# Feed-forward of an audio tower: tile products in four portions, convolution in three steps, gate exponential ahead of the scores

## The edit

The tile stage starts one step earlier (TL from 7 to 6), and its fifteen products are spread as 4, 4, 4 and 3 over the four steps of a group, where it was five in each of three steps; the tiles alternate between their two PSUM banks across groups as well. The three convolution instructions of a group go to three successive VectorE steps. The exponential of the gates is placed before the exponentials of the scores in ScalarE's step, where it was last. The feed-forward begins with the attention's step 64, where it was 63 (EARLY from 1 to 0).

```diff
-EARLY = 1
+EARLY = 0
...
-    ZS, ZT, VS, TL, TA, CV, LG, SC, PT, MX, OT, OA = 1, 2, 6, 7, 8, 9, 10, 12, 13, 14, 14, FFN_SKEW
+    ZS, ZT, VS, TL, TA, CV, LG, SC, PT, MX, OT, OA = 1, 2, 6, 6, 8, 9, 10, 12, 13, 14, 14, FFN_SKEW
...
-            n = (j - TL) % 4
-            if n < 3 and there(b, BATCH):
+            s = (j - TL) % 4
+            if there(b, BATCH):
                 u, c = (j - TL) % 8 // 4, groups(i, j, TL)
                 if opening(b):
                     pe.wait_ge(att_a["eq"], 2 * BATCH)
-                if isinstance(b, int):
-                    pe.wait_ge(d["zT"], 4 * c + 4)
-                if due(3 * c + n - 1):
-                    pe.wait_ge(a["tile"], 3 * c + n - 1)
-                for k, (x, w, r) in enumerate(PASSES):
-                    last = nc.tensor.matmul(B_TILE[n % 2][:, 0:G * SP], w[:, r, n * 128:(n + 1) * 128],
+                for q in range(4 * s, min(4 * s + 4, 15)):
+                    n, (x, w, r) = q // 5, PASSES[q % 5]
+                    if q == 0:
+                        pe.wait_ge(d["zT"], 4 * c + 4)
+                    if q % 5 == 0 and due(3 * c + n - 1):
+                        pe.wait_ge(a["tile"], 3 * c + n - 1)
+                    last = nc.tensor.matmul(B_TILE[(n + u) % 2][:, 0:G * SP], w[:, r, n * 128:(n + 1) * 128],
                                             zpart(x, u).rearrange("p b s -> p (b s)"),
-                                            start=(k == 0), stop=(k == len(PASSES) - 1))
-                last.then_inc(p["tile"], 1)
+                                            start=(q % 5 == 0), stop=(q % 5 == 4))
+                    if q % 5 == 4:
+                        last.then_inc(p["tile"], 1)
...
-                src = B_TILE[n % 2][:, 0:G * SP].rearrange("p (b s) -> p b s", b=G)[:, :, 0:S]
+                src = B_TILE[(n + u) % 2][:, 0:G * SP].rearrange("p (b s) -> p b s", b=G)[:, :, 0:S]
...
+            b = t - LG - 2
+            if (j - LG - 2) % 4 == 0 and there(b, BATCH):
+                act.wait_ge(g["shift"], groups(i, j, LG + 2) + 1)
+                nc.scalar.activation(gexp[:, :, :], gexp[:, :, :], ACT.Exp).then_inc(a["gexp"], 1)
             b = t - SC
...
-            b = t - LG - 2
-            if (j - LG - 2) % 4 == 0 and there(b, BATCH):
-                act.wait_ge(g["shift"], groups(i, j, LG + 2) + 1)
-                nc.scalar.activation(gexp[:, :, :], gexp[:, :, :], ACT.Exp).then_inc(a["gexp"], 1)
...
-            b = t - CV
-            if (j - CV) % 4 == 0 and there(b, BATCH):
+            b, n = t - CV, (j - CV) % 4
+            if n < 3 and there(b, BATCH):
                 u, c = (j - CV) % 8 // 4, groups(i, j, CV)
                 x, y = q0[u][:, :, :], q0c[u][0:HD, :, :]
-                dve.wait_ge(a["tile"], 3 * c + 1)
-                nc.vector.tensor_scalar(y, x[:, :, 1:S + 1], f_cw[:, 1:2], f_cbs[:, 0:1], ALU.mult, ALU.add)\
-                    .then_inc(d["conv"], 1)
-                dve.wait_ge(d["conv"], 3 * c + 1)
-                nc.vector.scalar_tensor_tensor(y, x[:, :, 0:S], f_cw[:, 0:1], y,
-                                               ALU.mult, ALU.add).then_inc(d["conv"], 1)
-                dve.wait_ge(d["conv"], 3 * c + 2)
-                nc.vector.scalar_tensor_tensor(y, x[:, :, 2:S + 2], f_cw[:, 2:3], y,
-                                               ALU.mult, ALU.add).then_inc(d["conv"], 1)
+                if n == 0:
+                    dve.wait_ge(a["tile"], 3 * c + 1)
+                    nc.vector.tensor_scalar(y, x[:, :, 1:S + 1], f_cw[:, 1:2], f_cbs[:, 0:1], ALU.mult, ALU.add)\
+                        .then_inc(d["conv"], 1)
+                else:
+                    dve.wait_ge(d["conv"], 3 * c + n)
+                    nc.vector.scalar_tensor_tensor(y, x[:, :, 2 * n - 2:2 * n - 2 + S], f_cw[:, 2 * n - 2:2 * n - 1], y,
+                                                   ALU.mult, ALU.add).then_inc(d["conv"], 1)
```

## What the kernel has to compute

```
gate  = softmax(relu(x @ Wg1 + bg1) @ Wg2 + bg2)          # 3 experts
top_w = softmax(the two largest of gate)
q, k  = split(x @ Wqk + bqk)                              # per expert 64 wide
q[0]  = conv3(q[0]) + conv_b                              # depthwise, along the frames
k[1], v[1] = + 4 rows more (masked for all 125 frames)
ys[e] = softmax(mask(q[e] @ k[e].T / 8)) @ v[e]
h     = h + concat(ys * w_e) @ Wp + bp
```

## The kernel as it stood

| what | value |
|---|---|
| time, median of 3 | 682.78 us |
| the profiled execution: time, span | 684.96 us, 683.2 us |
| busy, PE (TensorE) / DVE (VectorE) / ACT (ScalarE) / POOL (GpSimd) | 626.2 / 557.6 / 493.3 / 302.4 us |
| 85 to 383 us (attention): PE busy, granted clock | 283.57 of 298 us, 0.95 |
| 448 to 640 us (feed-forward): PE busy, DVE busy, granted clock | 187.62, 156.08 of 192 us, 1.00 |
| there, DVE's gate sum (L1292) waits for POOL | 20.3 us, 11 times |

### Profiler output for the unedited kernel

The page is one execution under the profiler, slowest core; times in us unless marked ns, Lnnn a source line. Parts: engine busy times, 40 slices in busy tenths (PEclk is TensorE's granted clock), DMA queues, the critical chain, the costliest instruction groups (busy, mean ns, idle before and its releaser), DMA issues.

```text
span 683.2 us, 18847 instructions
## 1 busy us (share of the span) xinstructions
PE 626.2 (92%) x5460; PEld 495.8 (73%) x5460; DVE 557.6 (82%) x1809; ACT 493.3 (72%) x1633; POOL 302.4 (44%) x513
## 2 busy tenths in 40 slices
PE   5899379999999999999988589999999999999996
PEld 2564236788887787888767478888888888888874
DVE  1689888999999999999976568888888888888653
ACT  3899216888888888888776457777777777777764
POOL 2233515766666666666675133333333333323220
PEclk9999655999999999999999989999999999999999
DMA  5420000000000000000000000000000000000001
GB/s 120 117 66 8 1 1 1 2 3 0 0 0 0 0 0 0 0 0 0 2 3 1 1 0 20 24 23 22 22 19 21 22 22 22 22 21 20 25 28 35
DMA packets 19827, 11.88 MB, mean 17 GB/s; under 512 B 10222, under 2 KB 19496, under 8 KB 19788
## 3 DMA queue, kind: packets, MB, share of 16 engines
q1 hardware_dynamic: 18848, 11.23, 6.1%
q10 hardware_dynamic: 940, 0.17, 0.2%
HBM read 5.15 MB, written 6.14 MB: 17 GB/s over the span
## 4 chain that ended last, share of the span: by engine, by line
PE 49%; DVE 19%; ACT 9%; issue 8%; POOL 1%; POOLq 0%; DVEq 0%; ACTq 0%
PE bank L725 8%; PE bank L837 6%; PE bank L825 5%; PE bank L1196 3%; ACT f_prob L1255 3%; PE bank L740 3%; PE bank L733 3%; PE bank L791 3%; PE bank L773 2%; DVE mxk L908 2%; PE bank L810 2%; PE bank L1151 2%; PE bank L1208 2%; DVE f_q0c L1353 2%; PE bank L1174 2%
## 5 line engine op out<-in xcount | busy, mean ns | idle before, releaser
L1019 POOL TENSOR_TENSOR kl<-kf,kh 125x768 f16<-125x768 f32 x64 | 105.1, 1642 | 9.4 <-POOL kh L1013 0.5
L1413 POOL TENSOR_TENSOR f_rstd<-f_vare,neg_half 125x1 f32<-125x1 f32 x64 | 35.4, 554 | 136.8 <-DVE f_vare L1331 136.8
L1255 ACT ACTIVATE f_prob<-bank,f_nmax 125x125 f32<-125x125 f32 x192 | 67.4, 361 | 18.9 <-DVE f_nmax L1327 18.9
L861 ACT ACTIVATE qf<-bank 128x375 f32<-128x375 f32 x128 | 62.2, 486 | 22.5 <-PE bank L740 21.6
L857 ACT ACTIVATE kf<-bank 125x384 f32<-125x384 f32 x128 | 63.0, 493 | 17.7 <-PE bank L733 17.7
L1013 POOL CAST kh<-kf 125x768 f16<-125x768 f32 x64 | 52.8, 824 | 47.0 <-PE bank L791 39.3
L908 DVE TENSOR_REDUCE mxk<-bank 125x6 f32<-125x384 f32 x128 | 65.6, 553 | 4.1 <-PE bank L725 2.3
L908 DVE TENSOR_REDUCE mx_all<-bank 125x384 f32 (+1 forms) x128 | 66.8, 527 | 0.6 <-PE bank L725 0.2
L958 DVE TENSOR_REDUCE cbd<-bank 64x90 f32<-64x270 f32 x128 | 55.2, 432 | 1.2 <-PE bank L791 0.2
L837 PE MATMUL bank<-w_vo,rnT 84*125 84x192 f32 x256 | 54.0, 334 | 0.9 <-ACT rnT L895 0.9
L1208 PE MATMUL bank<-f_wp,f_mixT 128*125 128x192 f32 (+1 forms) x256 | 52.8, 328 | 0.5 <-ACT f_mixT L1249 0.5
(11 more groups left out here) (220 smaller groups left out, 2103.7 us busy)
## 6 DMA issues: line engine op xcount, KB each, us to landing
out<-h_all SPq DMA_DIRECT2D x64, 93.8 KB
xg<-in_x SPq DMA_DIRECT2D x16, 195.3 KB
f_w<-in_f_w SPq DMA_DIRECT2D x1, 304.0 KB
f_w<-in_f_w SPq DMA_DIRECT2D x2, 152.0 KB
wqk_a<-in_wq SPq DMA_DIRECT2D x1, 144.0 KB
wqk_a<-in_wk SPq DMA_DIRECT2D x1, 144.0 KB
wv_a<-in_wv SPq DMA_DIRECT2D x1, 144.0 KB
projb<-in_projb SPq DMA_DIRECT2D x1, 144.0 KB
```

The source lines that it names most:

```text
L861: nc.scalar.activation(qf[u % 4][:, 3 * half:3 * half + 3, 0:S], B_X[half][:, 0:3 * S].rearrange("p (n s) -> p n s", n=3), ACT.Exp).then_i ...
L1019: nc.gpsimd.tensor_tensor(kl[(j - KQ) % 2][:, :], kf[(j - KQ) % 2][:, :], kh[(j - KQ) % 2][:, :], ALU.subtract).then_inc(g["kl"], 1)
L1255: last = nc.scalar.activation(prob[u][:, e, :], B_S[0:S, e * S:(e + 1) * S], ACT.Exp, bias=nmax[u][:, e:e + 1], accum_out=den[u][:, e:e + 1])
```

## On the chip

The edit saved 2.4% of the run time.

The changed kernel took 667.61 us (median of 4 runs, 667.46 to 667.64), beside 683.61 us for the kernel before on the same chip (4 runs, 682.55 to 685.47): a ratio of 0.9763, 95% interval 0.9738 to 0.9787, so 16.0 us less. The forecast was 675.5 us, range 671 to 681.

What follows compares the result with a forecast made beforehand. The prediction took TensorE to set the feed-forward loop's cycle, losing about 0.84 us of 17.8 us to waits for VectorE. It summed 682.8 - 10 (loop) + 2.5 (later start) = 675.3 us, and predicted 675.5 us, range 671 to 681.

Steps and rivals of the forecast that it cites:

- TensorE bound in the loop, a light step wasted: Feed-forward loop: the step without tile product lasts 4.21 us, packed about 3.37; packing gains 0.7 to 0.85 us a group.
- VectorE late for two reasons: Feed-forward loop: gate exponential last in ScalarE's step, up to 1.4 us late; 2.5 us of convolution before the next reciprocal.
- Even portions: Feed-forward loop: with tile products in portions each TensorE step holds 4.23 us, so that the slack is even.
- The handover: Where feed-forward joins attention: starting one attention step, about 4.7 us, later costs 2 to 3 us, being partly absorbed.
- The end: Ends of the feed-forward: they stay bound by latency, so the gain holds over some 13 of the 16 groups.
- The sum: Whole kernel: 682.8 us less 10 us gained plus 2.5 us for the later start, 675.3 us.
- The rival by which the start costs 4.7 us and ScalarE holds up the scores: Handover and ScalarE's step: full start cost, late scores, gain shrunk to 1 us, time 686 us; slower given 0.07.

## Looking back

### Why the prediction was right in the loop and wrong at the handover

**The main cause.** In the loop TensorE no longer waits for VectorE: the cycle of four feed-forward steps fell from 17.86 to 16.96 us, 10.7 us over 12 cycles, of 17.9 us between the two profiled executions. Another 5.3 us were gained where the feed-forward starts beside the attention, and 1.8 us at the end. Of the parts, the convolution spread over three VectorE steps does most by itself: with it alone the kernel took 674.21 us, ratio 0.9853, some 10 of the 16 us, and the cycle was 17.22 us. It is not the only way to that gain: with the convolution left in one step and all the rest changed the kernel took 672.14 us, so that on top of the rest it is worth some 4.5 us. And without any spreading, the end of one collision gives nearly as much: the third convolution instruction ran beside GpSimd's gate product and took 1.32 us instead of 0.73 us. With the convolution left in one step and the gate product cut to one column of 33, the cycle was 17.27 us and the time 676.39 us. The Trainium skill, page SBUF — State Buffer, section "SBUF: two separate sides", says that VectorE and GpSimd share a pair of ports, and that a VectorE instruction with two SBUF inputs and a GpSimd instruction that reads SBUF take turns at it, each for its whole length. The trace agrees: the VectorE instruction, which reads two tiles, was 0.59 us longer, the GpSimd one took 1.34 us, and 0.96 us where it ran clear of the convolution, with that spread.

**TensorE bound in the loop, a light step wasted (right).** The forecast was that the step without tile products would be packed, 0.7 to 0.85 us a cycle. The cycle fell by 0.90 us, from 17.86 to 16.96 us, a little more than forecast, and TensorE has no idle time there. The four steps last 4.24 us on average, where the forecast had 4.23 us.

**VectorE late for two reasons (right, but the two do not add up).** The forecast named the late gate exponential and the convolution as two causes. Both lie in one chain: VectorE's gate sum waits, through GpSimd, for the exponential, and the convolution follows in the same VectorE step. As long as the convolution stood in one step, the exponential mattered: with portions and later start in place, moving it to the front took the kernel from 684.06 to 672.14 us and the cycle from 18.11 to 17.30 us, and the gate sum's wait ahead of a convolution fell from 1.86 to 0.60 us. Once the convolution is spread, its place is worth next to nothing: put back behind the scores in the changed kernel, it gave 668.01 us and a cycle of 17.00 us, and moved in front beside the spread convolution alone, the same 17.22 us as without. So GpSimd's wait of 1.4 us a cycle is a loss only while VectorE is late anyway. The 2.5 us of convolution were read as plain work to be spread; 0.59 us of them was the collision, which the forecast did not see.

**Even portions (seen as a side matter).** They were expected to even out the slack. By themselves they are a loss in the loop: with them and the later start alone the cycle was 18.11 us. On top of the other two parts they, with the later start, take it from 17.22 to 16.96 us: a packed light step of 3.40 us is followed by a step of 4.78 us, in which TensorE waits for ScalarE to have read the scores' bank, and steps of 4.3 us leave that round trip its time.

**The handover (the step that failed).** The forecast put the later start at a cost of 2 to 3 us and counted no gain of the other parts there. The feed-forward's step 2, the first with TensorE work, did come 3.1 us later, less than the 4.7 us that the forecast had estimated for an attention step, but step 16, where the regular cycles begin, came 5.3 us earlier (415.95 to 410.61 us). So this term has the wrong sign, and its miss of nearly 8 us is the largest. The delay was treated as lost time, and the ramp behind it as so much work to absorb. In fact the ramp was bound by waits between engines that work through attention and feed-forward in one program order. With the later start alone step 16 came 2.1 us earlier; with the portions as well 3.8 us earlier; with the whole change 5.3 us. The convolution spread and nothing else brought it forward by 2.9 us, but put back into one step in the changed kernel it cost only 0.6 us: here, too, the parts do not add up. Before, a division of the attention stood behind the feed-forward's convolution in VectorE's order, and TensorE idled 2.54 us for it; in the next step it idled 3.08 us for ScalarE, which stood at an exponential of the gate logits until VectorE had made its operand. After the second idle time the granted clock was 0.50 in a stretch of 4 us, that is 1.2 GHz of 2.4 GHz; with the whole change it was 1.00 throughout the handover. The Trainium skill, page TensorE: Matmul & The Clock Gate, section "Part 1: The HAM clock gate (the "warmup" mystery)", has the clock at these two levels, the lower one after idling; the trace agrees, though idle times of 2.00 to 2.54 us left it at either level here.

**The end.** The steps behind step 64 took 51.1 us instead of 53.0; the forecast counted 13 cycles' gain in all, one of them here, and the 1.8 us are about twice that.

**The sum.** The forecast had 10 us from the loop and its ends less 2.5 us for the start; the spans show 10.7 and 1.8 us from the loop and the end and 5.3 us from start and handover, 17.9 us in the profiled executions and 16.0 us in the medians. The rival by which the start costs 4.7 us and ScalarE holds up the scores (686 us) is refuted: with the start alone moved the kernel was not slower (ratio 0.9976, 0.9957 to 0.9995), and in the changed kernel's loop TensorE has no wait left.

What stays open: how the 5.3 us of the handover divide among the parts and the clock, beyond these steps in one order of adding them, since idle times, clock and order act on one another there; and what the gate exponential moved in front by itself would have gained, which was not run.

### What to carry to other kernels

When an instruction takes longer in one place of the trace than in others of its shape, look at what the other engines run beside it before counting it as work; here 0.59 us of overlap with GpSimd made up most of the 0.90 us a cycle that the loop lost. A long wait of an engine that has slack is no loss by itself, and two delays in one chain do not add up: try each alone, and each with the other taken away. Where two pipelines are joined, price the overlap from the waits in the joined steps; starting the second one later can shorten it.

### What the runs showed of the hardware

- A VectorE instruction with two tiles as inputs grew from 0.73 to 1.32 us beside GpSimd's product of 125x396 elements, and was back at 0.73 us with that product cut to 125x12. The convolution's first instruction, which reads one tile only, was stretched as well where it met that product: 1.15 us at the handover, in the kernel before and in the changed one, against 0.53 us in the loop, and 0.52 us at the handover with the product cut.
- Nearly the same idle time left TensorE's clock at either level. After 2.54 us of idling in the kernel before, 2.37 us with portions and later start alone and 2.13 us in the changed kernel it stayed at 2.4 GHz. After 2.14 us in the changed kernel with the gate exponential put back it was granted 0.57 on average in the 4 us behind, and the five products of L1174 there were 0.21 us apart instead of 0.11 us; after 2.00 us in the kernel before with the small gate product it was granted 0.50 from 386 to 390 us.
